# Row-sum stream: diagonal tiles get two buffers of their own

**Profiler page.** How to read it: one execution, slowest core, us unless ns; L and a number is a source line. 1 busy time by engine, 2 the same in 40 slices (tenths; PEclk the granted TensorE clock), 3 DMA queues, 4 the chain that set the end, 5 groups by cost and what they waited for, 6 DMA issues and landing times. The chain is left out here.

```text
span 2978.7 us, 30315 instructions
## 1 busy us (share of the span) xinstructions
PE 2649.2 (89%) x10760; PEld 1831.0 (61%) x10760; DVE 2478.2 (83%) x1502; ACT 1536.7 (52%) x2292; POOL 928.7 (31%) x741
## 2 busy tenths in 40 slices
PE   1256778999989999798899999999999989999998
PEld 1133334444467787565677777777767766787877
DVE  7776767676669899599999999999999996888887
ACT  1111110000057777444566676766666755787876
POOL 0000000000000000000355465555555525888873
PEclk9667889999999999899999999999999999999999
DMA  8887878786769999100233333323333339999997
GB/s 354 352 367 314 366 307 370 318 360 274 316 265 361 356 356 332 70 0 0 78 105 122 102 128 106 122 96 123 115 119 106 115 119 361 367 391 373 396 370 292
DMA packets 151942, 710.71 MB, mean 239 GB/s; under 512 B 20400, under 2 KB 20784, under 8 KB 83184
## 3 DMA queue, kind: packets, MB, share of 16 engines
q1 hardware_dynamic: 137152, 671.22, 58.2%
q0 software_dynamic: 12944, 33.18, 3.3%
q10 hardware_dynamic: 1696, 4.39, 0.4%
HBM read 696.06 MB, written 12.65 MB: 238 GB/s over the span
## 5 line engine op out<-in xcount | busy, mean ns | idle before, releaser
L543 ACT ACTIVATE v<-zz 128x1024 f32<-128x1024 f32 x512 | 524.5, 1027 | 449.2 <-PE zz L1143 405.1
L696 POOL TENSOR_TENSOR itL<-ringS,itH 128x512 fp32r<-128x512 f32 x384 | 493.4, 1292 | 348.1 <-ACT itH L550 346.2
L915 DVE MAX8 top<-v 128x8 f32<-128x8192 f32 x64 | 555.8, 8684 | 25.9 <-ACT v L543 25.8
L921 DVE FIND_INDEX8 idx<-top,v 128x8 uint32<-128x8192 f32 x64 | 555.8, 8685 | 0.0
L974 DVE TENSOR_TENSOR tL<-ringT,tH 128x1024 fp32r<-128x1024 f32 x300 | 365.1, 1261 | 103.5 <-ACT tH L608 99.8
L1141 PE MATMUL zz<-zTH 128*128 128x512 f32 x1024 | 437.2, 427 | 0.0
L1027 PE MATMUL ab<-ring,v 128*128 128x512 f32 x624 | 307.8, 649 | 131.6 <-DMA ring<-adj_in 71.5
L820 DVE TENSOR_TENSOR sums<-sums,ring 128x2048 f32<-128x2048 f32 x128 | 293.3, 2291 | 156.7 <-DMA ring<-adj_in 153.9
L1143 PE MATMUL zz<-zTH,zTL 128*128 128x512 f32 x1024 | 408.2, 399 | 0.0
L1142 PE MATMUL zz<-zTL,zTH 128*128 128x512 f32 x1024 | 405.8, 396 | 0.0
L759 POOL DMA_INDIRECT nbr<-hs_dram,I x256 | 351.1, 1371 | 87.9 <-issue 82.6
(11 more groups left out here) (129 smaller groups left out, 3834.4 us busy)
## 6 DMA issues: line engine op xcount, KB each, us to landing
v<-adj_in SPq DMA_DIRECT2D x248, 1024.0 KB, 6.9
ringT<-adj_in SPq DMA_DIRECT2D x160, 1024.0 KB, 7.4
ring<-adj_in SPq DMA_DIRECT2D x128, 1024.0 KB, 16.6
ringS<-adj_in SPq DMA_DIRECT2D x384, 256.0 KB, 3.1
v<-x_in ACTq DMA_DIRECT2D x8, 512.0 KB, 8.5
h_dram<-v POOLq DMA_DIRECT2D x8, 512.0 KB, 8.5
xr<-x_in SPq DMA_DIRECT2D x16, 256.0 KB, 5.8
nbr<-hs_dram,I POOLq DMA_INDIRECT x256, 6.2
```

Source lines behind the costliest of these rows:

```text
L543: act.activation(v[:, (t % 2) * N + p * ZP:(t % 2) * N + (p + 1) * ZP], zz[(t * NP + p) % 3][:, :], ACT.Copy).then_inc(v_copied, 1)
L696: pool.tensor_tensor(itL[:, i % HL], ringS[:, i % RS], itH[:, i % HL].bitcast(F32), ALU.subtract).then_inc(lo_ready, 1)
L915: dve.max(top8[:, t % BLK], v[:, (t % 2) * N:(t % 2 + 1) * N]).then_inc(maxed, 1)
L921: dve.max_index(idx8[:, t % BLK], top8[:, t % BLK], v[:, (t % 2) * N:(t % 2 + 1) * N]).then_inc(top_found, 1)
```

**Old kernel.**

| | before |
|---|---|
| median of three runs | 2981.43 us (2977.79 to 2984.89) |
| the profiled execution | 2980.55 us |
| its span in the trace | 2978.7 us |
| TensorE matmul busy | 2649.2 us (89%) |
| VectorE busy | 2478.2 us (83%) |
| ScalarE busy | 1536.7 us (52%) |
| mean granted TensorE clock | 0.946 |
| moved by DMA | 710.71 MB, mean 239 GB/s |

**Task.**

```python
h = jnp.maximum(_layernorm(x, axis=-1), 0.0)           # x: 8192 x 128
def _lap_mul(A, x):
    d = 1.0 / jnp.sqrt(jnp.sum(A, axis=-1))
    return d[:, None] * (A @ (d[:, None] * x))
z = leaky_relu(_lap_mul(adj, h) @ W1 + b1, 0.1)        # adj: 8192 x 8192, float32
S = exp(-sqrt(pairwise squared distances of z) / 2), the 4 largest of each row kept, 0 elsewhere
out = x + _lap_mul(S + adj, h) @ W2 + b2
```

**Patch.** The two diagonal tiles that can be alive at once lie in `own_tile`, in memory that was a filler before, with semaphores of their own. The ring of 8 buffers then carries only the other 15 tiles of each block row. The order of the stream, of the additions and of the multiplications is the same as before.

```diff
@@ -106,7 +106,7 @@
             hh = sb("hh", [P, 2, W], F32R, high_rows_only)
         zr = sb("zr", [P, 2, W], F32, early)
         with ExitStack() as first_pass:
-            sb("under_sums", [P, 4 * HW], F32, first_pass)
+            own_tile = sb("own_tile", [P, 2, TW], F32, first_pass)
             sums = sb("sums", [P, 2, TW], F32, first_pass)
         sH = sb("sH", [P, 4, HW], F32R, early)
         sL = sb("sL", [P, 4, HW], F32R, early)
@@ -166,6 +166,7 @@
         h_made = sem("h_made")
         h_stored = [sem(f"h_stored{i}") for i in range(2)]
         a_loaded = [sem(f"a_loaded{i}") for i in range(RB)]
+        own_loaded = [sem(f"own_loaded{i}") for i in range(2)]
         summed = sem("summed")
         used = sem("used")
         rs_ready = sem("rs_ready")
@@ -254,11 +255,11 @@
 
             own = [(ib, jg) for jg in range(ib)]
             if ib:
-
                 own.insert(sum(jg < ib for jg in stream(ib)[0:5]), (ib - 1, ib - 1))
             return own
 
         N1 = C * C
+        RINGED = C * (C - 1)
         first_list = [pair for ib in range(C) for pair in first_order(ib)] + [(C - 1, C - 1)]
         used_at = {place_of(ib, jg): i for i, (ib, jg) in enumerate(first_list)}
         FIRSTS = len(first_list)
@@ -277,6 +278,22 @@
 
         def slot1(s):
             return ring1[:, s] if s < 4 else ring2[:, s - 4]
+
+        def turn(n):
+
+            return n // C * (C - 1) + n % C
+
+        def ring_tile(c):
+            return c // (C - 1) * C + c % (C - 1)
+
+        def tile1(n):
+            return own_tile[:, n // C % 2] if n % C == C - 1 else slot1(turn(n) % RB)
+
+        def wait_loaded(engine, n):
+            if n % C == C - 1:
+                engine.wait_ge(own_loaded[n // C % 2], 16 * (n // C // 2) + 16)
+            else:
+                engine.wait_ge(a_loaded[turn(n) % RB], 16 * (turn(n) // RB) + 16)
 
         def group_of(gi):
             return gi // C, gi % C
@@ -344,15 +361,19 @@
                     sp.wait_ge(used, used_at[n] + 1)
 
             for n in range(N1):
-                s = n % RB
-                if n >= RB:
-                    free_first(n - RB)
-                sp.dma_start(slot1(s), at[n // C, stream(n // C)[n % C]].rearrange("p r w -> p (r w)")
-                             ).then_inc(a_loaded[s], 16)
+                src = at[n // C, stream(n // C)[n % C]].rearrange("p r w -> p (r w)")
+                if n % C == C - 1:
+                    if n >= 2 * C:
+                        free_first(n - 2 * C)
+                    sp.dma_start(tile1(n), src).then_inc(own_loaded[n // C % 2], 16)
+                else:
+                    if turn(n) >= RB:
+                        free_first(ring_tile(turn(n) - RB))
+                    sp.dma_start(tile1(n), src).then_inc(a_loaded[turn(n) % RB], 16)
             for m, (i, k) in enumerate(second_tiles):
                 s = m % 4
                 if m < 4:
-                    free_first(N1 - RB + m)
+                    free_first(ring_tile(RINGED - RB + m))
                 else:
                     sp.wait_ge(sh_ready, 2 * (m - 4) + 2)
                     sp.wait_ge(sl_ready, 2 * (m - 4) + 2)
@@ -524,7 +545,7 @@
             act.wait_ge(rs_ready, C)
             for m in range(END):
                 if m < SECONDS:
-                    act.wait_ge(a_loaded[m % 4], 16 * (N1 // RB + m // 4) + 16)
+                    act.wait_ge(a_loaded[m % 4], 16 * (RINGED // RB + m // 4) + 16)
                     if m < C - 1:
                         split_h(m + 1)
                     high_second(m, 0)
@@ -809,15 +830,15 @@
             def add_tile(ib, pos):
                 n = ib * C + pos
                 total = sums[:, ib % 2]
-                dve.wait_ge(a_loaded[n % RB], 16 * (n // RB) + 16)
+                wait_loaded(dve, n)
                 if pos == 1:
-                    dve.wait_ge(a_loaded[(n - 1) % RB], 16 * ((n - 1) // RB) + 16)
+                    wait_loaded(dve, n - 1)
                     if ib >= 2:
                         dve.wait_ge(rs_ready, ib - 1)
-                    dve.tensor_tensor(total, slot1((n - 1) % RB), slot1(n % RB), ALU.add).then_inc(summed, 2)
+                    dve.tensor_tensor(total, tile1(n - 1), tile1(n), ALU.add).then_inc(summed, 2)
                 else:
                     dve.wait_ge(summed, n)
-                    dve.tensor_tensor(total, total, slot1(n % RB), ALU.add).then_inc(summed, 1)
+                    dve.tensor_tensor(total, total, tile1(n), ALU.add).then_inc(summed, 1)
 
             centre(0)
             variance(0)
@@ -1020,9 +1041,9 @@
                 n = place_of(ib, jg)
                 if ib >= 2 and jg == 0:
                     pe.wait_ge(acc_copied, ib - 1)
-                pe.wait_ge(a_loaded[n % RB], 16 * (n // RB) + 16)
+                wait_loaded(pe, n)
                 pe.wait_ge(hs_ready, jg + 1)
-                a = slot1(n % RB)
+                a = tile1(n)
                 for r in range(JT):
                     last = pe.matmul(ab[ib % 2][:, :], h_all[:, jg * JT + r], a[:, r * W:(r + 1) * W],
                                      start=jg == 0 and r == 0, stop=jg == ib and r == JT - 1)
```

**Outcome.** New time over old: 0.9681, so faster.

| | before | after |
|---|---|---|
| median | 2981.12 us (4 runs, 2977.79 to 2984.89) | 2885.99 us (4 runs, 2876.98 to 2895.27) |
| the profiled execution | 2980.55 us | 2876.98 us |
| its span in the trace | 2978.7 us | 2875.1 us |
| mean granted TensorE clock | 0.946 | 0.953 |

The ratio is 0.9681, with a 95% interval of 0.9648 to 0.9714: about 95 us less. The profiled execution of after is the lowest of its four, so the two spans differ by 103.6 us. One more execution of the kernel before, taken beside the experiments, ran in a slower state (3130.44 us at a granted clock of 0.82) and does not enter the ratios.

A forecast was written before the change was run, and what follows sets the result against it. Most first-pass block rows were taken as bound by the DMA stream, the last few by TensorE. Rows 1 to 10 gaining about 5 us each and row 11 about 1, some 50 us off 2981, gave 2929 us, between 2903 and 2955.

The forecast's parts named there:

- the held diagonal tile makes a hole, and that the hole goes: Block-row starts, first pass: diagonal tile keeps its buffer, four queue issues take 29.93 us; out of the ring, the hole goes.
- 5 us a row would come back: First pass, rows 1 to 10: 16.8 MB fall from 48.9 us at 343 GB/s to 44.2 at 380.
- TensorE would hold rows 10 and 11 at 44 and 48 us: First pass: 3.6 us for each of ib + 1 tiles plus 5.05 us row sums; row 11 gains about 1 us.
- the later rows would change nothing: First pass after row 11: bound by TensorE, 51 us in row 12, so they gain nothing.
- all of the gain lies on the path: Whole kernel: some 50 us all shorten the time, since every later stage waits for the first pass.
- The way to a slower kernel, a lower granted clock for TensorE: First pass: clock 0.67 instead of 0.90, some 6 us more in seven rows, 3023 us; chance of slower 0.04.

**Why the prediction was right in kind and short by nearly half.**

The main cause of the measured 95 us: in the kernel before, the diagonal tile held a buffer of an in-order ring (buffers are refilled in the order of the stream, so one that is held stops all behind it) until TensorE had multiplied it. In the block row whose trace was read finely the DMA stood for 8.6 us in all, and the busy share of its engines was only 0.79 to 0.85 in each of rows 1 to 11, where it is 0.96 to 1.01 after the change. With the hold alone released and the ring left at 8 buffers (TensorE multiplied a fixed copy of one tile in place of the diagonal ones, so the true diagonal products were left out), the kernel took 2890.9 us instead of 2981.3. The change took 2886.0.

- **That the held diagonal tile makes a hole, and that the hole goes: right.** Ten buffers with the diagonal still among them gave 2928.8 us and left a hole of 3.8 us; six ring buffers and two for the diagonal, eight in all as before, gave 2893.6 us. So the hold is the cause; more depth only shortens what it costs, here by two tiles a row.
- **That 5 us a row would come back (48.9 us for a row's 16.8 MB at 343 GB/s against 44.2 us at an estimated 380 GB/s): this is the step that failed, a term of the sum sized at half.** Rows 1 to 11 went from 51.0 to 41.5 us, 9.5 us each. Both ends of the subtraction were off. The 380 GB/s was set a little below the 394 GB/s of the first 50 us, and that was no steady rate but a mean with the start-up in it. The kernel before, split finer (the last three columns are granted TensorE clock, DMA share and GB/s):

```profile
0.00:10.00 10.00, 0.00 (x0) 0.00 (x0) 2.62 (x3) 1.33 (x2) 1.20 (x9) 1.00 0.83 320
10.00:20.00 10.00, 0.00 (x0) 0.00 (x0) 5.23 (x8) 7.10 (x26) 0.73 (x1) 1.00 0.94 379
20.00:30.00 10.00, 0.00 (x0) 0.00 (x0) 9.51 (x5) 0.00 (x0) 0.00 (x0) 1.00 1.02 426
30.00:40.00 10.00, 0.00 (x0) 0.00 (x0) 9.55 (x5) 0.00 (x0) 0.00 (x0) 1.00 1.01 422
40.00:50.00 10.00, 0.00 (x0) 0.00 (x0) 9.43 (x5) 0.00 (x0) 0.00 (x0) 1.00 1.02 423
```

  The stream's own rate stood there: 422 to 426 GB/s once it ran, and it is 418 GB/s over rows 1 to 11 after the change. The Trainium skill, page "HBM Reference", section "Specifications (TRN2)", puts a core that streams alone near 425 GB/s; this trace agrees, with 422. By that figure a block row of 16.8 MB would be an estimated 39.5 us, against the 41.5 us measured. The other end was one stretch: 16.8 MB at its 343 GB/s are 48.9 us, while the eleven rows took 51.0 us on average, since the DMA moved 341 GB/s x 561.5 us = 191 MB in them and the eleven rows of tiles are only 185 MB: x and h go through the same engines. Two more readings were at hand. The DMA share stood beside both rates: 343 GB/s at 0.84 and 394 GB/s at 0.96 both make an estimated 410 GB/s for full engines, or 41 us a row. And VectorE's wait of 7.80 us for the tile behind the hole is already more than the 5 us that the rates gave.
- **That TensorE would hold rows 10 and 11 at 44 and 48 us: wrong.** VectorE went through them in 40.5 us each. The 5.05 us for the row sums was read where the granted clock had fallen (to 0.70 and 0.50 in the two stretches of 2 us from 466 to 470 us); at a granted clock of 1.00 they take 3.63 us, and a tile 13.74 / 4 = 3.43 us (four tiles of the changed kernel from 602.13 to 615.87 us), which makes 41.4 and 44.8 us. The stream also runs ahead of TensorE by what the buffers hold, so TensorE's excess is paid in later rows.
- **That the later rows would change nothing: off by 9.5 us, against the change.** Rows 12 to 15 took 231.1 us instead of 221.6, because TensorE enters them with work left over: its row sums of row 11 ended 12.6 us after VectorE began row 12, where it had been 0.6 us. After the change it is busy for 390.5 of the 392.3 us that rows 8 to 15 take. What a row gained while the stream was the limit, TensorE partly takes back where it is the limit.
- **That all of the gain lies on the path, since every later stage waits for the first pass: right.** What follows the first pass took 2132 us after and 2141 us before.
- **The way to a slower kernel, a lower granted clock for TensorE: did not occur.** Over rows 1 to 11 the granted clock was 0.82 before and 0.84 after.

The sum that the rows give: 11 x 9.5 = 104.6 us won, 9.5 us given back, so 95 us of first pass. The medians differ by the same 95 us, an agreement closer than the 18 us over which the runs of after spread can bear out.

**What to carry to other kernels.**

In an in-order ring, the tile that is held longest sets how far the stream can run ahead; a buffer of its own for that tile is worth the whole hold, while as many buffers added to the ring were worth only their own tiles (95 us against 52 us here for the same 2 MB). Size a hole by the time in which the DMA moves nothing, read in stretches of a few microseconds, and take the stream's rate from a stretch in which it never stops; the mean of a stretch with a start-up or a hole in it understates the gain. When a stream gets faster, ask which engine's total work then sets the end, since it pays back in the last rows what its backlog was.

**What the runs showed of the hardware that was not expected.**

One queue of 1 MB tiles, with 6 MB of other traffic beside it, kept all 16 DMA engines full: 418 GB/s over 457 us, at a busy share of 1.01, beside VectorE at 416 of those 457 us and TensorE at 358. The tail of the same kernel reads tiles of the same size at a share of 1.01 too, and moves 392 GB/s there (2600 to 2700 us). Row gathers and stores of the result run beside the tiles in that stage; whether they are the reason, no run here shows.
